# Input transposes moved a group ahead, and the first quad's rotations built on chip, in a three-layer feature-crossing kernel

**Trace summary.** The page is one execution under the profiler, slowest core; times in us unless marked ns, Lnnn a source line. Parts: engine busy times, 40 slices in busy tenths (PEclk is TensorE's granted clock), DMA queues, the critical chain, the costliest instruction groups (busy, mean ns, idle before and its releaser), DMA issues.

```text
span 1384.7 us, 21992 instructions
## 1 busy us (share of the span) xinstructions
PE 1267.2 (92%) x5945; PEld 1013.3 (73%) x5945; DVE 1149.0 (83%) x3643; ACT 796.1 (57%) x2462; POOL 975.7 (70%) x951
## 2 busy tenths in 40 slices
PE   0159989999999999999999999999999999999997
PEld 0037767777877888777887778777887778778876
DVE  4039989999889997999889997899879998899860
ACT  3115565566556665567556674666656674566542
POOL 7528868887778857886778867787678864555640
PEclk9999999999999999999999999999999999999998
DMA  8311131212212131212212131211312131111201
GB/s 252 89 64 51 51 76 49 65 52 76 61 51 57 48 78 39 64 55 71 70 36 63 46 76 47 70 54 58 75 36 61 48 81 50 60 53 45 48 1 16
DMA packets 102710, 84.53 MB, mean 61 GB/s; under 512 B 45530, under 2 KB 72156, under 8 KB 102508
## 3 DMA queue, kind: packets, MB, share of 16 engines
q1 hardware_dynamic: 91338, 77.99, 18.8%
q0 software_dynamic: 9984, 2.58, 2.2%
q10 hardware_dynamic: 1264, 2.56, 0.6%
HBM read 66.96 MB, written 10.85 MB: 56 GB/s over the span
## 4 chain that ended last, share of the span: by engine, by line
PE 60%; DVE 13%; DMA 10%; SPq 6%; issue 5%; POOL 4%; ACT 1%; DVEq 0%; POOLq 0%
PE u_ps L446 39%; PE x_ps L421 8%; DVE parts L706 8%; DMA x_rot<-xt_rows 6%; PE post_ps L470 4%; SPq L315 4%; PE post_ps L463 4%; POOL xg L373 3%; DMA xt_rows<-xt 2%; PE post_ps L479 2%; DVE z_ps L643 2%; SPq L329 2%; DMA x_rows<-xp 1%; DVE z_lo L634 1%; POOL parts L262 1%
## 5 line engine op out<-in xcount | busy, mean ns | idle before, releaser
L706 DVE SCALAR_TENSOR_TENSOR parts<-u_ps,xp,parts 128x128 f32<-128x128 f32 x2816 | 776.2, 345 | 61.3 <-PE u_ps L446 55.1
L262 POOL TENSOR_TENSOR parts<-parts 128x1024 f32<-128x1024 f32 x508 | 620.7, 1222 | 262.2 <-DVE parts L706 150.0
L615 ACT ACTIVATE parts<-u_ps,xp 128x128 f32<-128x128 f32 x1920 | 553.5, 372 | 342.0 <-PE u_ps L446 339.1
L446 PE MATMUL u_ps<-w_hi,x_hi 128*128 128x512 f32 (+1 forms) x1280 | 554.9, 434 | 33.7 <-DVE parts L706 30.7
L446 PE MATMUL u_ps<-w_lo,x_hi 128*128 128x512 f32 (+1 forms) x1280 | 496.6, 388 | 0.0
L446 PE MATMUL u_ps<-w_hi,x_lo 128*128 128x512 f32 (+1 forms) x1280 | 496.5, 388 | 0.0
L373 POOL DMA_INDIRECT xg<-tbl,ids_all x312 | 295.8, 948 | 97.1 <-issue 70.8
L446 PEld LDWEIGHTS u_ps<-w_hi,x_hi 128*128 128x128 f32 x1280 | 241.6, 189 | 128.7 <-DVE parts L706 78.7
L446 PEld LDWEIGHTS u_ps<-w_hi,x_lo 128*128 128x128 f32 x1280 | 240.7, 188 | 49.3
L446 PEld LDWEIGHTS u_ps<-w_lo,x_hi 128*128 128x128 f32 x1280 | 242.4, 189 | 41.6
L553 ACT ACTIVATE z_hi<-z_ps 117x512 fp32r<-117x512 f32 (+1 forms) x217 | 131.4, 605 | 147.9 <-DVE z_ps L643 146.4
(11 more groups left out here) (56 smaller groups left out, 594.4 us busy)
## 6 DMA issues: line engine op xcount, KB each, us to landing
x_rot<-xt_rows SPq DMA_DIRECT2D x192, 234.0 KB
x2r<-x SPq DMA_DIRECT2D x256, 32.0 KB
xg<-tbl,ids_all POOLq DMA_INDIRECT x312
xt_rows<-xt SPq DMA_DIRECT2D x32, 156.0 KB
x_rot<-xt_rows SPq DMA_DIRECT2D x32, 156.0 KB
w_twice<-L_rec_f SPq DMA_DIRECT2D x4, 760.5 KB
x_rows<-xp SPq DMA_DIRECT2D x8, 320.0 KB, 3.9
blk<-x_rows SPq DMA_DIRECT2D x128, 20.0 KB
```

Of the source, the lines that this page charges most:

```text
L262: eng.tensor_tensor(s[:, to:to + count], s[:, to:to + count], s[:, of:of + count], ALU.add).then_inc(add_step, 1)
L446: last = pe.matmul(out, x1[:, q % 2, r * P:(r + 1) * P], w[:, cols], start=(k == 0), stop=(k == 2))
L615: act.activation(parts[:, i % 2, features_of(True, i, u) + k, :], u_ps[s % RING][:, k * M:(k + 1) * M], ACT.Copy, scale=xp[:, j % 2, i, f: ...
L706: dve.scalar_tensor_tensor(acc, prod, x0, acc, ALU.mult, ALU.add).then_inc(dve_part, 1)
```

**Starting point.**

- Time before, median of 3 runs: 1388.27 us (1386.66 to 1388.57)
- The profiled execution's own time: 1386.52 us
- Its span: 1384.7 us
- PE busy: 1267.2 us (92%)
- VectorE busy: 1149.0 us (83%)
- GpSimd busy: 975.7 us (70%)
- ScalarE busy: 796.1 us (57%)

**Computes.**

```python
e = jnp.stack([tbl_0[ids[:, 0]], ..., tbl_38[ids[:, 38]]], axis=1)     # (1024, 39, 16)
x0 = xk = e
for W in (f0, f1, f2):                       # (39*39, 128), (128*39, 128), (128*39, 128)
    z = jnp.einsum('bfd,bgd->bfgd', x0, xk).reshape(b, f * g, d)
    cur = jnp.einsum('bpd,pm->bmd', z, W)
    outs.append(cur)
    xk = cur
z = jnp.sum(jnp.concatenate(outs, axis=1), axis=-1).reshape(1024, -1)
h = jnp.concatenate([z, dense_ctx], axis=1)
h = jnp.maximum(h @ W_top1 + b_top1, 0.0)
h = jnp.maximum(h @ W_top2 + b_top2, 0.0)
y = h @ W_top3
```

**Change tried.** For groups 1 to 7, x0 is permuted, transposed and stored to its own rows in DRAM during the group before, into the bank post_ps instead of a_ps. ScalarE later copies the transposed quad from SBUF into a_ps (`stand_by`), and each chunk's rotation is read back as soon as the product of the quad before has used that chunk of x_rot.

For the first quad, no rotation goes through DRAM: VectorE and ScalarE copy the rotated features of xp to xr, TensorE transposes each chunk, and VectorE multiplies it from PSUM. GpSimd makes the permutations of quads 1 to 3 of group 0. In quad 1 the products come at slots 5, 8, ... instead of -4, 0, .... While the last four gathers of group 0 are outstanding, TensorE runs 48 transposes of the identity into z_ps, which nobody reads.

```diff
+WARM_GATHERS, WARM = 4, 48
+
+XR_ACT, XR_DVE = (2, 4, 6), (0, 1, 3, 5)
...
-T_AT, XT_AT = -16, -14
+A_AT = -10
 Z_AT = [-4 + 4 * c for c in range(CHUNKS)]
-HI_AT = [at + 2 for at in Z_AT]
-LO_AT = [at + 3 for at in Z_AT]
-L0_AT = [at + 9 for at in Z_AT]
-X1H_AT, X1L_AT, S0_AT = L0_AT[-1] + 1, L0_AT[-1] + 2, L0_AT[-1] + 4
+Z1_AT = [5 + 3 * c for c in range(CHUNKS)]
+HI, LO, L0 = 2, 3, 9
+X1H_AT, X1L_AT, S0_AT = Z_AT[-1] + L0 + 1, Z_AT[-1] + L0 + 2, Z_AT[-1] + L0 + 4
+
 
 DT_SLOT = 18
 P2_SLOT = [27 + 4 * t for t in range(NBLK)]
 S2_SLOT, S2_PER_SLOT = 114, 2
 MLP1_SLOT, MLP2_SLOT, MLP3_SLOT = 140, 148, 154
 S0_COPY_SLOT = 149
-XP0_AT = [XT_AT - QSLOTS + 1 + k for k in range(QUADS - 1)]
-XP_SLOT = [94 + 4 * q for q in range(QUADS)]
-
-GATHER_LAST, GATHER_FROM = 8, 11
+
+XP_SLOT = [82 + 4 * q for q in range(QUADS)]
+XP_T_SLOT = (93, 99, 158, SLOTS + 2)
+XT_AFTER = 2
+LAST_HALF_SLOT, Y_SLOT, DENSE_SLOT, HALF_SLOT, BLOCKS_SLOT = 11, 15, 16, 96, 112
+
+GATHER_LAST, GATHER_FROM = 7, 10
...
-        xt = sb("xt", [2 * F, COLS])
+        xt = sb("xt", [RPC * F, 2, COLS])
...
+        xr = p2[:].rearrange("g f m -> g (f m)")[:, 0:CHUNKS * TQ * RPC * F].rearrange("g (c d p) -> g c d p", c=CHUNKS, d=TQ)
...
+        first_banks = (*u_ps, z_ps)
...
+        def permute_x0(copy, g, q):
+
+            return copy(xp[:, g % 2, TQ * q:TQ * (q + 1), 0:RPC * F].rearrange("p d (r f) -> p d r f", f=F),
+                        xg[:].rearrange("p (f d) -> p d f", d=D)[:, TQ * q:TQ * (q + 1), :].unsqueeze(2)
+                        .broadcast_to([P, TQ, RPC, F]))
+
+        def rotate_x0(copy, c):
+
+            first = xp[:, 0, 0:TQ, RPC * c:RPC * c + F]
+            stretches = bass.AP(tensor=first.tensor, offset=first.offset,
+                                ap=[first.ap[0], first.ap[1], [1, slabs_of(c)], first.ap[2]])
+            return copy(xr[:, c, :, 0:rows_of(c)].rearrange("p d (k f) -> p d k f", f=F), stretches)
...
+            def store_xt(n):
 
                 sp.wait_ge(xt_copied, n + 1)
-                reach(sp, z_ready, CHUNKS * n)
-                sp.dma_start(xt_rows, xt[:]).then_inc(xt_rows_in, 16)
-                sp.wait_ge(xt_rows_in, 16 * (n + 1))
-                for c in range(CHUNKS):
-                    stretches = bass.AP(tensor=xt_rows.tensor, offset=xt_rows.offset + RPC * c * COLS,
-                                        ap=[[COLS, slabs_of(c)], [COLS, F], [1, COLS]])
-                    sp.dma_start(x_rot[0:rows_of(c), c, :], stretches).then_inc(rot_in[c], 16)
+                reach(sp, z_ready, CHUNKS * (n - 2 * QUADS + 1))
+                sp.dma_start(xt_rows[n % (2 * QUADS)], xt[0:2 * F, n % 2, :]).then_inc(xt_rows_in[n % 2], 16)
+
+            def rotate(n, c):
+
+                sp.wait_ge(xt_rows_in[n % 2], 16 * ((n + 1) // 2))
+                if n > 1:
+                    sp.wait_ge(z_ready, CHUNKS * (n - 1) + c + 1)
+                rows = xt_rows[n % (2 * QUADS)]
+                stretches = bass.AP(tensor=rows.tensor, offset=rows.offset + RPC * c * COLS,
+                                    ap=[[COLS, slabs_of(c)], [COLS, F], [1, COLS]])
+                sp.dma_start(x_rot[0:rows_of(c), c, :], stretches).then_inc(rot_in[c], 16)
...
-            rotate(0)
-            rotate(1)
+            store_xt(1)
+            for c in range(CHUNKS):
+                rotate(1, c)
+            store_xt(2)
...
+                    if next_x0(j, s, XT_AFTER):
+                        store_xt(next_x0(j, s, XT_AFTER))
+                    for n, c in rotations_due(j, s):
+                        rotate(n, c)
...
-            gathers(0, 0, F)
+            gathers(0, 0, F - WARM_GATHERS)
+            pool.nop().then_inc(nearly_gathered, 1)
+            gathers(0, F - WARM_GATHERS, F)
+            pool.wait_ge(gathered, 16 * F)
+            for q in range(1, QUADS):
+                permute_x0(pool.tensor_copy, 0, q).then_inc(xp0_ready, 1)
...
+            def transpose_x0(n):
+                g, q = divmod(n, QUADS)
+                xp_is_ready(pe, g, q + 1)
+                if n > 1:
+                    pe.wait_ge(xt_copied, n)
+                if q == 0:
+                    reach(pe, p2_copied, NBLK * (g - 1))
+                if q > 1:
+                    reach(pe, y_copied, g - 1)
+                out = post_ps if n else a_ps
                 for r in range(TQ):
-                    last = pe.transpose(a_ps[0:RPC * F, r * P:(r + 1) * P],
-                                        xp[:, g % 2, q * TQ + r, 0:RPC * F], ident[:])
+                    last = pe.transpose(out[0:RPC * F, r * P:(r + 1) * P], xp[:, g % 2, q * TQ + r, 0:RPC * F], ident[:])
                 last.then_inc(xt_ready, 1)
+
+            def transpose_rotated(c):
+
+                if c in XR_ACT:
+                    pe.wait_ge(xr_act, XR_ACT.index(c) + 1)
+                else:
+                    pe.wait_ge(xr_dve, XR_DVE.index(c) + 1)
+                if c >= len(first_banks):
+                    pe.wait_ge(z_ready, c - len(first_banks) + 1)
+                rows = rows_of(c)
+                for r in range(TQ):
+                    last = pe.transpose(first_banks[c % len(first_banks)][0:rows, r * P:(r + 1) * P], xr[:, c, r, 0:rows], ident[:])
+                last.then_inc(rot0_ready, 1)
...
+            pe.wait_ge(w1_lo_ready, BANKS)
+
+            pe.wait_ge(nearly_gathered, 1)
+            for _ in range(WARM):
+                pe.transpose(z_ps[:, 0:P], ident[:], ident[:])
+            transpose_x0(0)
+            for c in range(CHUNKS + 2):
+                if c < CHUNKS:
+                    transpose_rotated(c)
+                if c >= 2:
+                    layer0(0, 0, c - 2)
+                if c == 2:
+                    transpose_x0(1)
+            transpose_x0(2)
...
+            def copy_xt(n):
+                act.wait_ge(xt_ready, n + 1)
+                reach(act, a_ready, n - 2)
+                if n == 2:
+                    act.wait_ge(z_ready, CHUNKS)
+                reach(act, xt_rows_in[n % 2], 16 * ((n - 1) // 2))
+                act.activation(xt[:, n % 2, :], (post_ps if n else a_ps)[0:RPC * F, :], ACT.Copy).then_inc(xt_copied, 1)
+
+            def stand_by(n):
+
+                act.wait_ge(xt_copied, n + 1)
+                act.wait_ge(z_ready, CHUNKS * n)
+                act.activation(a_ps[0:RPC * F, :], xt[:, n % 2, :], ACT.Copy).then_inc(a_ready, 1)
+
+            def x1_high(n):
+                act.wait_ge(l0_done, CHUNKS * (n + 1))
+                reach(act, u_ready, QSLOTS * (n - 1))
+                act.activation(x1_hi[:, n % 2, :], x1_ps[:], ACT.Copy).then_inc(x1_hi_ready, 1)
...
+                if next_x0(j, s, XT_AFTER):
+                    copy_xt(next_x0(j, s, XT_AFTER))
+                if due(j, s, A_AT, 0) and due(j, s, A_AT, 0)[0] > 1:
+                    stand_by(due(j, s, A_AT, 0)[0])
...
-            permute_x0(0, 0)
-            for s in before_group0():
-                ahead(0, s)
-                if s in XP0_AT:
-                    permute_x0(0, XP0_AT.index(s) + 1)
+            permute(0, 0)
             act.wait_ge(w1_lo_ready, BANKS)
+            act.wait_ge(xp_ready, 1)
+            for c in XR_ACT[:2]:
+                rotate_x0(lambda out, x: act.activation(out, x, ACT.Copy), c).then_inc(xr_act, 1)
+                if c == XR_ACT[0]:
+                    copy_xt(0)
+            copy_xt(1)
+            for c in XR_ACT[2:]:
+                rotate_x0(lambda out, x: act.activation(out, x, ACT.Copy), c).then_inc(xr_act, 1)
+            stand_by(1)
+            x1_high(0)
+            copy_xt(2)
...
                     if c == 0:
-                        dve.wait_ge(xt_copied, n + 1)
-                    dve.wait_ge(rot_in[c], 16 * (n + 1))
+                        dve.wait_ge(a_ready, n)
+                    dve.wait_ge(rot_in[c], 16 * n)
                     reach(dve, z_lo_ready, CHUNKS * (n - 1) + c)
-                    dve.tensor_tensor(z0[0:rows, c, :] if n == 0 else z_ps[0:rows, :], a_ps[0:rows, :], x_rot[0:rows, c, :],
-                                      ALU.mult).then_inc(z_ready, 1)
+                    dve.tensor_tensor(z_ps[0:rows, :], a_ps[0:rows, :], x_rot[0:rows, c, :], ALU.mult).then_inc(z_ready, 1)
...
+            def first_product(c):
+                rows = rows_of(c)
+                dve.wait_ge(xt_copied, 1)
+                dve.wait_ge(rot0_ready, c + 1)
+                dve.tensor_tensor(z0[0:rows, c, :], first_banks[c % len(first_banks)][0:rows, :], xt[0:rows, 0, :],
+                                  ALU.mult).then_inc(z_ready, 1)
...
+            for c in XR_DVE[:2]:
+                rotate_x0(dve.tensor_copy, c).then_inc(xr_dve, 1)
+            for c in range(CHUNKS):
+                if c < len(XR_DVE) - 2:
+                    rotate_x0(dve.tensor_copy, XR_DVE[c + 2]).then_inc(xr_dve, 1)
+                first_product(c)
+            x1_low(0)
+            sum_x1(0)
```

(184 more changed lines are left out.)

3 lines of the change are left out of this document (removed).

**Forecast.** The prediction took a latency chain with the rotations' DRAM round trip to bound the prologue, VectorE's work to floor group 0, and PE to limit later groups: 1388 - 17 - 9 - 8 = 1354 us, between 1340 and 1367.

**After the run.** The edit saved 2.4% of the run time.

The kernel after takes 1354.08 us (median of 4 runs, 1353.83 to 1354.67) against 1387.54 us before (4 runs): a ratio of 0.9759, 95% interval 0.9742 to 0.9776. The profiled execution took 1353.92 us, its span is 1352.1 us.

What follows compares the result with a forecast made beforehand.

Steps and rivals of the forecast that it cites:

- The step that priced it: First quad, without the DRAM round trip: PE sets the pace, layer 1 starts at 72 us, a gain of 17 us.
- an estimate of 69.5 us: Prologue: the early end of the forecast start of layer 1, between 69.5 and 77.5 us.
- PE held until 56 us: Prologue: the unread transposes may occupy PE until 56 us.
- one of 77.5 us: Prologue: the late end of the forecast start of layer 1, between 69.5 and 77.5 us.
- the forecast's own speed-up: First quad: transposes at 0.16 us each against 0.29 in the prologue; PE's 22 us shrink by that ratio to 12.
- 9 us forecast: Group 0: early rotations and later products of quad 1 remove stalls, gaining 9 us.
- the floor of a stage of 161 us: Group 0: VectorE's 147 us of busy time limits how far the 161 us stage can shrink.
- 8 us forecast: Groups 1 to 7: VectorE's 22.0 us of waits for rotations go away, gaining 8 us.
- its ceiling: Groups 1 to 7: PE idles only 2.7 us per group, 19 us over seven groups, which limits the gain.
- the rival named in the prediction: New in-order waits cost PE over 1.1 us in each of 31 quads, eating all 34 us; chance of slower 0.04.

**Why the prediction was right.**

**The total.** 1354 us were forecast, 1354.08 measured, inside 1340 to 1367. The range was earned by the mechanism, the hit by luck: the terms missed by 2 to 4 us each (17, 9 and 8 us forecast, 21.4, 6.6 and 4.7 measured) and cancelled.

**The main cause** is the first quad. Its rotations no longer go through DRAM and back: the first layer 1 matmul moved from 89.46 to 68.05 us, and with the DRAM round trip put back for that quad alone the kernel took 1374.51 us, 20.4 us more. That is most of the 33.5 us between the medians. The step that priced it was right in its mechanism (PE sets the pace, VectorE's products fit beside it) and short in size: 17 us forecast, 21.4 measured. The forecast took layer 1 to start at 72 us, between an estimate of 69.5 us, at full speed with PE held until 56 us, and one of 77.5 us at the prologue's speed; 68.05 us lies below both. PE was not held: it began at 53.75 us, ran at half clock to about 58.4 us and at full clock from there. And the forecast added up durations that overlap: four transposes (0.60 us) and a chunk of layer 0 (1.02 us) follow each other every 1.30 us at full clock, where the forecast's own speed-up gives 1.53 us. One load was left out of the forecast: VectorE also makes four of the seven rotated copies, and with the products it was busy for 4.63 of the 5.0 us from 53.7 us on. It made PE wait once, for 0.49 us, and only when PE was faster (with 172 unread transposes).

**The 48 unread transposes.** The prediction allowed that they bring PE to a higher speed for the first quad, and that they keep it occupied until 56 us. Neither came about: they ran fast themselves, but far too early. The semaphore that releases them stands behind the 35th of 39 gathers in GpSimd's program, but it was raised at 31.3 us, when 23 gathers had started. They ended 15.4 us before x0 came, and the granted clock was back at 0.50. With none the kernel took 1354.67 us, with 140 1354.69 us, with 172 1354.57 us. With 172, which ended 1.72 us before the first transpose of x0, four of these took 0.69 us instead of 1.20, but the clock fell soon after. As written, this part of the change is worth nothing that these runs can measure.

**Group 0.** 9 us forecast, 6.6 measured (153.1 to 146.5 us). Two waits of PE in the trace before, 4.6 us up to 97.07 us and 3.3 us up to 207.5 us, are gone, and with them two falls of the granted clock to about 0.50, for 3.4 us each. Shortly before the end of each of these waits VectorE itself had stood before a product, the first time for a rotation from DRAM:

```profile
93.93 0.70 DVE L643 TENSOR_TENSOR z_ps<-a_ps,x_rot 117x512 f32<-117x512 f32 x1 [4.02 <-DMA x_rot<-xt_rows]
...
205.70 0.70 DVE L643 TENSOR_TENSOR z_ps<-a_ps,x_rot 117x512 f32<-117x512 f32 x1 [3.11 <-issue]
```

That VectorE is the limit there fits: it is now busy for 141.5 of the 146.5 us, PE for 137.6. The prediction took VectorE's 147 us as the floor of a stage of 161 us, a stretch that reached into group 1. The gap that this left, 13.7 us, was about the true one (139.6 busy of 153.1 us, 13.5 us). But its 9 us were a choice within that gap: VectorE's work grew by 1.9 us, and 5.0 us of its idle time stayed.

**Groups 1 to 7.** 8 us forecast, 4.7 measured: groups 2 to 7 gained more than that, and group 1 lost. Groups 2 to 7 gained 11.8 us, 2.0 each, below the 2.7 us of PE idle time a group that the prediction used as its ceiling. That ceiling was no true one: group 2 gained 2.3 us, of which 1.1 are idle time of PE (2.1 to 1.0 us) and 1.2 are busy time (155.95 to 154.77 us), a term that the prediction did not have. VectorE's waits before the products fell from 22.0 to 0.7 us, as forecast. From 400 us on, where groups 2 to 7 lie, they were 13.9 us, against 11.8 us gained. By elimination the reason is that x0 is transposed, copied and stored well before it is read; no run put that back. The early read-back is not needed: delayed to 12 slots ahead of the quad before, as it was, it left these groups at 932 us in all and VectorE's waits at 3.7 us.

**Group 1 lost 7.0 us.** This is the rival named in the prediction, new waits in the one sync queue; it had been priced as 1.1 us in each of 31 quads, and came once. Group 0 is shorter now, so the last half of its sums is wanted sooner (PE was ready for them at about 241 us), while the early read-back puts seven transfers, six of 234 KB and one of 156, in the queue from 206 us on. A store behind them took 13.3 us, the sync engine waited for it and then issued four more rotations, and the transfers x2r<-x2, ready to go at 225.3 us, landed at 249.0. PE idled 8.0 us, and the granted clock fell and stood at about half for 7 us (0.53 from 246.4 to 253.4 us, during which PE worked for 4.3 us). With these transfers first in the queue the kernel took 1349.51 us, with the read-back delayed 1346.59 us; in both PE's wait was gone, and its cause is thereby shown. Why group 1 still takes 161.9 us in the first of them and 159.1 in the second, where groups 2 and 3 take 155.8, was not tried. In the trace of the first, VectorE waits 4.5 us for one of GpSimd's sums up to 286.7 us, PE idles 2.3 us behind it, and the granted clock is 0.50 from 288.2 to 291.6 us; in the second that wait is 2.0 us.

The Trainium skill, "DMA: Bandwidth & Descriptors", section "Queues, rings and completion order", says that each DMA engine consumes the descriptors of a ring in order. The trace agrees: the store issued at 218.57 us behind seven rotations took 13.32 us, one with nothing ahead of it 2.04 us.

**What to carry to other kernels.**

Fetching earlier is not free in a queue that others share: read back just early enough for the first use, and give the transfer with the nearest consumer its place first. When a stage gets shorter, look at what its successor needs from it, because slack that hid an order in a queue goes with it. And where something is to run "during the last gathers", look in the trace at when its semaphore is raised.

**What the runs showed of the hardware.**

A semaphore instruction of GpSimd's program is not an end of the indirect DMA instructions before it. At 31.3 us it was raised with 12 of the 35 gathers ahead of it not yet started by the trace:

```profile
L440 POOLq EVENT_SEMAPHORE  x1: 17/17/17, 31.3 to 31.3; - x1
```

The granted clock reads 1.00 in stretches before its first recorded change, also where PE is at its lower speed: without the unread transposes it reads 1.00 from 53 us on, yet four transposes took 1.17 us, as at 0.50 in the kernel after (1.20 us), and 0.60 us later on. In a prologue, durations say more than that column:

```profile
54.00:56.00 2.00, 2.00 (x8) 1.61 (x8) 2.00 (x3) 1.35 (x3) 1.75 (x2) 1.00 0.00 0
```

A burst of transposes alone brings PE to its higher level: 11 of the 48 took the 2.0 us from 32 us on, 0.18 us each, and 38 the 4.4 us from 34 us on, 0.12 us each. PE did not keep that level behind 172 of them: after pauses of 1.72 and 0.49 us, with 0.69 us of transposes between them, the granted clock was 0.50 at 56 us, with PE busy.

Durations of PE's instructions overlap: at full clock rows of 0.60 and 1.02 us repeat every 1.30 us. A sum of durations is longer than the time that PE takes; starts give the pace.
